# Row spreads read straight from the DRAM scratch, and the sides issued by ScalarE's queue

**Profile.** The page is one execution under the profiler, slowest core; times in us unless marked ns, Lnnn a source line. Parts: engine busy times, 40 slices in busy tenths (PEclk is TensorE's granted clock), DMA queues, the critical chain, the costliest instruction groups (busy, mean ns, idle before and its releaser), DMA issues.

```text
span 1450.8 us, 12596 instructions
## 1 busy us (share of the span) xinstructions
PE 1294.5 (89%) x4188; PEld 787.8 (54%) x4188; DVE 1122.0 (77%) x964; ACT 678.0 (47%) x774; POOL 999.7 (69%) x612
## 2 busy tenths in 40 slices
PE   0279999999999999999999999999999999999998
PEld 0046555655556555555655555555655665555556
DVE  1178898888886988888895987798888688878881
ACT  1044555544455554445553544554543455545542
POOL 6447877777786777778875777876777677654551
PEclk9779999999999999999999999999999999999998
DMA  7858888877888688889888588887788788776640
GB/s 207 216 165 216 211 209 191 199 198 196 196 218 207 148 198 201 200 208 220 218 189 201 154 202 206 208 196 192 198 203 200 194 192 189 197 196 173 140 102 1
DMA packets 79234, 274.06 MB, mean 189 GB/s; under 512 B 11055, under 2 KB 21039, under 8 KB 56000
## 3 DMA queue, kind: packets, MB, share of 16 engines
q1 hardware_dynamic: 68928, 270.61, 75.3%
q0 software_dynamic: 10240, 2.64, 1.7%
HBM read 270.58 MB, written 31.26 MB: 208 GB/s over the span
## 4 chain that ended last, share of the span: by engine, by line
PE 29%; DMA 27%; DVE 20%; POOL 10%; issue 9%; ACT 3%; SPq 2%; ACTq 0%; DVEq 0%; POOLq 0%
DMA right_sb<-x0t 22%; DVE kept L490 10%; PE z_ps L362 7%; POOL low L311 5%; PE z_ps L370 5%; PE z_ps L384 5%; POOL gathered L300 4%; PE z_ps L371 4%; DVE passing_ps L490 4%; PE z_ps L341 4%; DVE low L500 3%; DMA x_rows<-x0c 2%; ACT high L576 2%; DVE right_sb L510 2%; DMA x0t<-gathered 1%
## 5 line engine op out<-in xcount | busy, mean ns | idle before, releaser
L311 POOL TENSOR_TENSOR low<-kept,high 128x1024 fp32r<-128x1024 f32 x288 | 690.4, 2399 | 370.9 <-ACT high L576 342.1
L490 DVE TENSOR_TENSOR kept<-x_rows,z_ps 128x1024 f32<-128x1024 f32 x448 | 534.8, 1213 | 66.0 <-DMA x_rows<-x0c 33.8
L370 PE MATMUL z_ps<-high,w_high 128*128 128x512 f32 x960 | 423.5, 441 | 56.0 <-ACT high L576 55.4
L576 ACT ACTIVATE high<-kept 128x1024 fp32r<-128x1024 f32 x288 | 305.2, 1060 | 319.7 <-DVE kept L490 183.2
L384 PE MATMUL z_ps<-low,w_high 128*128 128x512 f32 x960 | 364.8, 460 | 48.0 <-POOL low L311 48.0
L371 PE MATMUL z_ps<-high,w_low 128*128 128x512 f32 x960 | 391.1, 407 | 0.0
L300 POOL DMA_INDIRECT gathered<-in_table,index_sb x320 | 309.2, 966 | 63.9 <-issue 49.2
L362 PE MATMUL z_ps<-kept,w_whole 128*128 128x512 f32 (+1 forms) x640 | 309.0, 600 | 5.0 <-DVE kept L490 5.0
L500 DVE TENSOR_TENSOR low<-passing_ps,high 128x1024 fp32r<-128x1024 f32 x192 | 233.8, 1218 | 90.4 <-ACT high L576 46.0
L370 PEld LDWEIGHTS z_ps<-high,w_high 128*128 128x128 f32 x960 | 189.7, 198 | 166.5 <-issue 72.7
L384 PEld LDWEIGHTS z_ps<-low,w_high 128*128 128x128 f32 x960 | 181.4, 196 | 178.8 <-issue 92.5
(11 more groups left out here) (22 smaller groups left out, 152.5 us busy)
## 6 DMA issues: line engine op xcount, KB each, us to landing
x_rows<-x0c SPq DMA_DIRECT2D x160, 1024.0 KB, 11.8
right_sb<-x0t SPq DMA_DIRECT2D x32, 1792.0 KB
x0c<-x0t SPq DMA_DIRECT2D x64, 320.0 KB
left_sb<-x0t SPq DMA_DIRECT2D x96, 80.0 KB
x0t<-x0t SPq DMA_DIRECT2D x32, 234.0 KB, 3.0
gathered<-in_table,index_sb POOLq DMA_INDIRECT x320, 8.3
x0t<-gathered SPq DMA_DIRECT2D x32, 80.0 KB
kept<-in_w_split SPq DMA_DIRECT2D x1, 1024.0 KB, 10.5
```

The costliest lines, as they stand in the source:

```text
L311: nc.gpsimd.tensor_tensor(low_of(k, la, j), product_of(k, la, j), high_of(k, la, j).bitcast(f32), ALU.subtract).then_inc(s_low_gpsimd[la], 1)
L370: nc.tensor.matmul(z, w_high[la][0:p, 2 * i + n, :], moving, start=(j == 0 and n == 0), stop=False)
L490: nc.vector.tensor_tensor(product_of(k, la, j), x0_rows[:, 2 * j:2 * j + 2, :], xk, ALU.mult).then_inc(s_prod[la], 1)
L576: nc.scalar.activation(high_of(k, la, j), product_of(k, la, j), ACT.Copy).then_inc(s_high[la], 1)
```

**Old kernel.**

- time, median of 3 runs: 1445.98 us (1445.82 to 1451.37)
- profiled execution, time / span: 1452.6 / 1450.8 us
- busy: TensorE, VectorE, GpSimd, ScalarE: 1294.5, 1122.0, 999.7, 678.0 us
- DMA moved: 274.06 MB, mean 189 GB/s
- mean granted TensorE clock: 0.955
- TensorE busy in 60 to 100 us, in 600 to 1000 us: 16.64 of 40, 376.84 of 400 us
- per tile: `x_rows<-x0c`: 5 transfers of 1024 KB
- per tile: `right_sb<-x0t`, `left_sb<-x0t`: 1792 KB, 3 x 80 KB
- per tile: `x0c<-x0t`: 2 x 320 KB
- layer 0 of tile 0 on TensorE: begins at 42.38, busy 8.61 us
- VectorE's first product of layer 1: at 80.91 us
- SyncE issuing one tile's sides: 3 left 1.10 us, right 0.39 us
- VectorE waits of `kept` for `x_rows<-x0c`: 33.8 us in 35 waits

**Computes.**

```python
e = jnp.stack([tbl_0[ids[:, 0]], ..., tbl_38[ids[:, 38]]], axis=1)      # (1024, 39, 16)
x0 = xk = e
for idx, (W, b) in enumerate([(w0, b0), (w1, b1), (w2, b2)]):           # W: (39, fk, 128), fk = 39, 64, 64
    z = jnp.einsum('bhd,bkd,hks->bsd', x0, xk, W) + b[None, :, None]
    z = jax.nn.relu(z)
    if idx != 2:
        xk = z[:, :64, :]
        direct.append(z[:, 64:, :])
    else:
        direct.append(z)
logit = jnp.sum(jnp.concatenate(direct, axis=1), axis=-1)               # (1024, 256)
h = jnp.concatenate([logit, dense_ctx], axis=1)
h = jnp.maximum(h @ W_top1 + b_top1, 0.0)
h = jnp.maximum(h @ W_top2 + b_top2, 0.0)
y = h @ W_top3
```

**Patch.**

`x0c` and its copies go. Each quad of `x0_rows` is loaded by two transfers, one for each half of the partitions, each of which reads one run of four rows (8 KB) of `x0t` 64 times; they wait for the store alone and not for the repeats. The sides of tile k+3 are issued by ScalarE in period k after z0 of tile k+1 is taken, instead of by SyncE. For the first tiles the order is new: the second store comes between spreads 2 and 3 of tile 0, sides and left side of tile 1 no longer stand ahead of z0 and layer 1 of tile 0. TensorE starts layer 0 when the first of two pair products is done.

```diff
-COPIES = 16
+PAIR_PIECES = (0, 4)
...
             def spread(k, q):
 
                 if k > 0:
                     sp.wait_ge(s_prod[2], PAIRS * (k - 1) + 2 * q + 2)
                 if q == 0:
-                    sp.wait_ge(s_copied[k % 4], 2 * 16 * (k // 4 + 1))
-                copies = x0c[k, :, q, :].unsqueeze(1)
-                sp.dma_start(x0_rows[:, QUAD * q:QUAD * (q + 1), :].rearrange("p c s -> p (c s)"),
-                             copies.broadcast_to([COPIES, 128 // COPIES, QUAD * COLS])).then_inc(s_x0[q], 16)
+                    sp.wait_ge(s_written, 16 * (k + 1))
+                for a in range(2):
+                    h = 2 * QUAD * q + QUAD * a
+                    sp.dma_start(x0_rows[HALF * a:HALF * (a + 1), QUAD * q:QUAD * (q + 1), :].rearrange("p c s -> p (c s)"),
+                                 rows_of(k, h, h + QUAD).unsqueeze(0).broadcast_to([HALF, QUAD * COLS])).then_inc(s_x0[q], 16)
...
             store(0)
             repeat(0)
-            copy(0)
-            sides(0)
             sp.wait_ge(s_w0_ready, 1)
-            for q in range(QUADS):
+            for q in (0, 1, 2):
                 spread(0, q)
             store(1)
             repeat(1)
-            copy(1)
-            sides(1)
+            for q in (3, 4):
+                spread(0, q)
...
             store(2)
             repeat(2)
-            copy(2)
             for k in range(TILES):
-                if k + 2 < TILES:
-                    sides(k + 2)
                 if k + 3 < TILES:
                     store(k + 3)
                     repeat(k + 3)
-                    copy(k + 3)
...
             def contract0(k):
-                pe.wait_ge(s_prod[0], 2 * (k + 1))
...
                 for c in range(SPREAD):
+                    if c in PAIR_PIECES:
+                        pe.wait_ge(s_prod[0], 2 * k + PAIR_PIECES.index(c) + 1)
...
             pair_products(0)
-            pair_products(1)
             dve.wait_ge(s_w_low, 2)
             for k in range(TILES):
                 layer(k, 1)
+                if k == 0:
+                    pair_products(1)
                 pair_products(k + 2)
...
         def _(act):
+            def sides(k):
+
+                if k >= TILES:
+                    return
+                act.wait_ge(s_repeated, 16 * (k + 1))
+                if k >= 2:
+                    act.wait_ge(s_mm[0], k - 1)
+                for n in range(BLOCKS):
+                    part = slice(OWN_ROWS * n, OWN_ROWS * (n + 1))
+                    act.dma_start(left_sb[part, k % 2, :], rows_of(k, 0, OWN_ROWS).rearrange("(h c) -> h c", c=COLS)).then_inc(s_sides[k % 2], 16)
+                start = rows_of(k, 0, SCRATCH_ROWS)
+                windows = bass.AP(start.tensor, start.offset, [[COLS, 128], [BLOCKS * COLS, SPREAD], [1, COLS]])
+                act.dma_start(right_sb[:, k % 2, :, :], windows).then_inc(s_sides[k % 2], 16)
...
                     if j == 4:
                         take_z2(k - 1)
+                if k == 0:
+                    sides(2)
+                    take_left(1)
                 take_left(k + 2)
                 take_z1(k)
                 for j in range(PAIRS):
...
                         take_z0(k + 1)
+                        sides(k + 3)
...
+            sides(0)
             take_left(0)
-            take_left(1)
             act.wait_ge(s_columns, 16)
             take_z0(0)
+            sides(1)
             for k in range(TILES):
                 period(k)
```

More of the change, by code:

```diff
@@ L126, in build @@
         x0t = nc.dram_tensor("x0t", (TILES, SCRATCH_ROWS * SAMPLES, DIM), f32, kind="Internal").ap()
-        x0c = nc.dram_tensor("x0c", (TILES, COPIES, QUADS, QUAD * COLS), f32, kind="Internal").ap()
         s_ids = sem("ids_loaded")
@@ L143, in build @@
         s_repeated = sem("rows_repeated")
-        s_copied = [sem(f"row_copies_written{n}") for n in range(4)]
         s_sides = [sem(f"sides_loaded{n}") for n in range(2)]
@@ L182, in product_of, with rows_of @@
             return kept[:, slot(KEPT, KEPT_RING, k, (la, j)), :, :]
+        def rows_of(k, first, end):
+            return x0t[k, first * SAMPLES:end * SAMPLES, :].rearrange("r d -> (r d)")
         def high_of(k, la, j):
@@ L197, in _ @@
         def _(sp):
-            def rows_of(k, first, end):
-                return x0t[k, first * SAMPLES:end * SAMPLES, :].rearrange("r d -> (r d)")
             def store(k):
@@ L214, in repeat @@
                              bass.AP(once.tensor, once.offset, [[piece, 16], [0, REPEATS], [1, piece]])).then_inc(s_repeated, 16)
[L216 to L233, removed]
             def spread(k, q):
@@ L473, in product @@
                 if la == 1 and j % 2 == 0:
-                    dve.wait_ge(s_x0[j // 2], 16 * (k + 1))
+                    dve.wait_ge(s_x0[j // 2], 2 * 16 * (k + 1))
                 if j == 0:
@@ L507, in pair_products @@
                 dve.wait_ge(s_left, k + 1)
-                for a, b in ((0, 4), (4, SPREAD)):
+                for a, b in zip(PAIR_PIECES, (*PAIR_PIECES[1:], SPREAD)):
                     right = right_sb[0:PAIR_ROWS, k % 2, a:b, :]
```

**Predicted.** The prediction took saturated DMA engines to bound the start and GpSimd's subtractions the 40.7 us steady period. 1446 - 15 (start) - 9 (steady tiles) = 1422, with 4 added for competing sides: 1426 us, range 1404 to 1444.

**Effect.** The edit cost 2.5% of the run time.

The changed kernel took 1481.91 us (median of 4 runs, 1477.97 to 1486.14) beside 1445.9 us for the kernel before: a ratio of 1.0254, 95% interval 1.0212 to 1.0296. It is slower by some 36 us, and lies outside the range of the prediction. The profiled execution has a span of 1484.3 us.

What follows compares the result with a forecast made beforehand.

Steps and rivals of the forecast that it cites:

- 15 us for layer 2 of tile 0 coming earlier: Start: earlier third store and separate sides queue let layer 2 of tile 0 begin about 15 us earlier, an estimate.
- forecast were 8 to 12: Start: the third store, which landed near 80 us, was expected some 8 to 12 us earlier.
- Layer 1 was to start near 50 to 55 us: Start: the new order lets layer 1 start near 50 to 55 us; little of that reaches the end.
- 9 us of gain: Steady tiles: sides landing 1 to 2 us earlier, taken as 0.3 us x 30 = 9 us saved.
- The 4 us for competition: Steady tiles: 4 us added to the time for sides now competing with the x0-row transfers.
- The same bytes still fill the DMA engines: Steady tiles: reason for taking only 0.3 us per tile instead of 0.4 to 1.2 us.
- GpSimd's subtractions set the period: Steady tiles: the 40.7 us period is set by GpSimd's subtractions, which start after the first products of layer 2.
- The strongest way to slower: x0 rows delayed by 64-fold reads or sides ahead of the last two transfers: 1463 us; slower overall had chance 0.11.

**Why the prediction was wrong.**

**The main cause.** Two parts of the change met in the DMA engines. Call the time from the issue of a tile's first x0-row transfer to the landing of the sides (the two inputs of layer 0's products) the train. A tile lasts one train and then, as a rule, 8.06 us more, in the kernel before, after, and in every variant. The train is filled with packets: 31.74 us of packet time per engine in 33.96 us before, 33.66 in 35.70 after. The change issues the sides early, in a second queue, beside the x0 rows, and has each 8 KB run of x0 rows read 64 times instead of 8. The 64-fold reads alone lengthened the 8 KB packets (591 to 605 ns) and added 0.5 us of packet time to a tile. The early sides alone lengthened the 2 KB packets (110 to 122 ns) but not the 8 KB ones (575 ns), and added 0.1 us. Together they gave 604 and 131 ns, and 1.9 us. With the early sides and all else of the change kept, but each run read 4 times from copies, the kernel took 1427.5 us (8 KB packets of 546 ns); with one copy per run, still read 64 times, 1488.8 us. With the 64-fold reads kept and the sides back behind the x0 rows it took 1439.6 us. Before, it was 1446; changed, 1481.9.

**The start: right in size.** The prediction took 15 us for layer 2 of tile 0 coming earlier, because the third store would land earlier. Layer 2 of tile 0 began on VectorE at 85.67 instead of 102.47 us, 17 us earlier; the left side of tile 2, which ScalarE takes ahead of it, came at 81.17 instead of 94.42 us: 13 us. The store came 14 us earlier, forecast were 8 to 12. Layer 1 was to start near 50 to 55 us. It started at 62.05 on VectorE and at 64.50 on TensorE, 19 us earlier than before and not some 30, because tile 0's own sides, now loaded beside the x0 rows, landed at 48.27 instead of 37.65 us, which the prediction did not consider. As predicted, not all of the 19 us lasted.

**The steady tiles: wrong in sign and size.** The prediction gave 9 us of gain for sides that land 1 to 2 us sooner and 4 us of loss for their competing with the x0 rows. They landed 1.7 us later after the first x0-row transfer, in the mean. From the left side of tile 2 to that of tile 31 the trace has 1230.5 us before and 1278.9 after: 48 us lost in 29 periods. With the 13 us gained at the start and about 2 us at the end this is the difference of the spans, 33.5 us. Three steps failed.

- The 4 us for competition is the term that was mis-sized most. With the sides put back behind the x0 rows and all else of the change kept, the stretch from the left side of tile 3 to that of tile 31 took 1190.6 us, and 1236.9 with them early: the competition cost 46 us. VectorE's waits for x0 rows rose from 33.8 to 189.6 us, but these were not the cost by themselves: with the sides moved alone they were 147.5 us, and the kernel lost 1.0%. The waits are absorbed before the sides land, as long as the train does not grow.
- "The same bytes still fill the DMA engines" was put down as a reason for a small gain. It takes the time of a byte as fixed. The changed kernel moves 21 MB less than before and is slower; the kernel with 16 copies per run moves 42 MB more than the changed one and is 54 us faster. What counted was the length of a packet, and in these runs it changed with how often its source was being read and with what was in flight beside it.
- "GpSimd's subtractions set the period" of 40.7 us. The period was read from one tile; its median over the kernel before is 41.6 us, and ScalarE waited for the landing of the sides in 29 of the 32 tiles. The period followed the train both ways: the median was 43.7 us after the change and 40.6 with 16 copies per run. The other path, over GpSimd and TensorE to z1 (the result of layer 1), does stand just behind: in the tile that the prediction read, z1 was ready 0.6 us before VectorE was free to use it.

**The danger was named but priced as an alternative.** The strongest way to slower was given as 64 reads of one 8 KB run, *or* sides ahead of the last x0 rows, at 1463 us. Alone, the direct reads gave 1451.5 us and the sides' move 1458.5 us, where the kernel before, measured beside them, took 1443.7. In the stretch from tile 3 to tile 31 these two lost 6.7 and 9.1 us, the changed kernel 50.1 us. The effects do not add: it was the *and* that cost.

A neighbouring rule holds here too: the Trainium skill, "DMA: Bandwidth & Descriptors", section "Issuing engines are not separate DMA queues", says that transfers run on the same 16 engines and interleave whichever engine started them, so that issuing from several engines saves little but the sequencer's time. The trace agrees: x0 rows alone move at 225 GB/s, beside the sides' queue at 173, with 41 for the sides.

**What stays open.** Why the chip takes longer over a run that is read 64 times while other reads are in flight was not tried: the runs show the length of the packets, not the place in the memory system where they wait. Nor was the number of reads varied between 8 and 64. The kernel with 4 reads per run has two transfers per quad and the new start as well, so how much of its 546 ns, against the 575 ns of 8 reads beside early sides, is due to the reads alone is not separated.

**What to carry to other kernels.**

Copies in DRAM that look like pure extra traffic can pay when many partitions read one short run: here 16 copies of each run, beside concurrent traffic, beat none by 54 us. Without concurrent traffic the gain from copies (8 of each run) was small: direct reads in their place cost 0.55%. When the DMA engines are full for most of a period, price a change by packet lengths in the stretch that it alters, with all that will be in flight there, and not by bytes; and test parts that meet in that stretch together as well as alone. A wait that grows (33.8 to 147.5 us) is no loss by itself: look for the stretch whose length moves one to one with the period.

**What the runs showed of the hardware.**

- With a second queue active, the DMA engines served the 8 KB packets of one and the 2 KB packets of the other in similar numbers (533 to 431 packets in 20 us), so the bytes went about 4 to 1 (3.46 to 0.82 MB) to the queue with the large ones. The transfer with small packets, issued in the midst, ended last all the same: 4 us behind the last 8 KB packet (31.59 of 35.70 us).
- Mean length of an 8 KB packet from DRAM to SBUF, by reads of its source: 605 ns at 64 reads and 591 at 8 with the sides behind; with the sides beside it 604 and 598 (64), 575 (8), 546 (4). A 2 KB packet of the sides took 108 to 110 ns behind the x0 rows, 122 to 123 beside x0 rows read 4 or 8 times, 131 to 133 beside those read 64 times.
- Splitting each quad into two transfers of 64 partitions, which was never changed alone, is at least no obstacle: the fastest kernel of the study (1427.5 us) has it.
